# Attention and feed-forward block on one core: stacked scores operand replaced by masked 32-row heads

## The chip, the cores and the metric

One core of a Trainium2 chip runs the whole kernel. The time is device microseconds of one execution; the number that counts is the median of several runs.

## What is computed

The input x has 4 batches of 128 channels and 16 x 16 = 256 tokens. Per batch the reference normalises over channels, normalises again inside the attention, applies gamma and beta, and computes Q, K and V for 8 heads of 16 channels:

```
t = (t - mu) * rsqrt(var + EPS) * gamma + beta
t = t @ Wqkv.T + bqkv                      # per head: Q, K, V of 16 channels
A = softmax(Q @ K.T / 4);  O = (A @ V) @ Wproj.T + bproj
x = x + O
t = t + (layernorm(t) @ w_lora.T) @ W.T     # w_lora is dequantised from 4-bit codes
```

So there are 32 pairs of batch and head, each with a 256 x 256 score matrix. The softmax subtracts a maximum per query before the exponential. Everything is fp32.

## The kernel before

The kernel is written by hand, one program per engine, with semaphores between them. Each engine takes its instructions in the order of its program, so a waiting instruction holds back all that stand behind it.

Front, per batch: TensorE (PE) turns x so that tokens lie on partitions (`x_turn`), VectorE (DVE) takes mean and variance by `bn_stats` and normalises, PE turns back (`t_turn`), ScalarE (ACT) applies gamma and beta (L330), PE projects (`project`, L639; `values_of`, L648). Q and K are then split into a high part in fp32r (L337, L338) and a low part (L475), `hl`. SyncE (SP) copies these by DMA into `stk` (L240): four blocks of 16 rows, so that one fp32r matmul with 64 rows of product terms gives a score at nearly fp32 accuracy, with two more rows for the maximum. The remaining rows are filled with constants (L271, L311, L449).

Middle, in a loop over steps `s` with one head per step on each side: `max_scores(v)` (L674) computes Q K^T with queries on partitions into bank SM, DVE takes the maxima (L486), scales and splits them per group of four heads (L493, L495), PE turns them (L616), ACT copies them (L407) and SP sends them into the two spare rows of `stk` (L247). `LAG` = 11 steps later `exp_scores(v)` (L725) computes the transposed scores with the maximum already subtracted by these rows, and ACT takes the exponential (L415). `values(g)` (L738) multiplies with V, four heads at once in four column groups of the array; a column of ones in `vp` gives the sum for the division.

Tail, per batch: turn, division on DVE (L569, L571), turn, projection, residual, second norm by `bn_stats`, turn, feed-forward product (L774, L775), result (L550). The last batch has its own unrolled form in two halves (L581 to L603). GpSimd (POOL) meanwhile dequantises the 4-bit weight: 16 picks (L291), a tree of additions (L295), a scaling (L298).

Of the kernel before, what the change touches and what calls it, by code (L numbers as in the profile page):

```python
# [5 lines left out]
ALU = mybir.AluOpType  # L6
ACT = mybir.ActivationFunctionType
AX_X = mybir.AxisListType.X
F32 = mybir.dt.float32
F32R = mybir.dt.float32r  # L10
I32 = mybir.dt.int32
# [11 lines left out]
def metaformer_kernel(nc, x, gamma, beta, wqkv, bqkv, wproj, bproj, qidx, scales, wffn, out):  # L23
# [5 lines left out]

# [12 lines left out]
    TERMS = 4  # L42
    SROWS = TERMS * D
    MROWS = 2
    GH = 4
    NG = NH // GH
    NGRP = B * NG
    NB = B * NH
    NM, NX = 3, 2
    EARLY = 2  # L50
    LAG = 11
    TURN_MAX = 7
    DVE_FROM = NB
    BANKS = NX + NM
    NE = 12
    assert C == P and NT == 2 and D == 16 and T == 256
# [5 lines left out]
    with ExitStack() as ctx:  # L62
# [11 lines left out]
        xb = sb("xb", [P, B, T])  # L74
        ident = sb("ident", [P, P])
        gcol, bcol, bpcol = sb("gcol", [P, 1]), sb("bcol", [P, 1]), sb("bpcol", [P, 1])
        bvcol = sb("bvcol", [P, 1])
        bpv = sb("bpv", [P, 1])
        bqk = sb("bqk", [P, 2])
        wqkv_n = sb("wqkv_n", [P, 3, C])  # L80
        wproj_n, wffn_n = sb("wproj_n", [P, C]), sb("wffn_n", [P, C])
        wqk_t = sb("wqk_t", [P, 2, D, NH])
        wv_t = sb("wv_t", [P, NH, D])
        wx_t = sb("wx_t", [P, 2, C])
        wproj_t, wffn_t = wx_t[:, 0, :], wx_t[:, 1, :]
        qidx_i, qidx_f = sb("qidx_i", [P, C], I32), sb("qidx_f", [P, C])
        scale_s = sb("scale_s", [P, C // NF4_BLOCK])
        pick = sb("pick", [P, len(NF4), C])
        lora_s = sb("lora_s", [P, C // NF4_BLOCK, NF4_BLOCK])
        w2_t = sb("w2_t", [P, C])  # L90
        eps1, eps2 = sb("eps1", [P, 1]), sb("eps2", [P, 1])
        const = sb("const", [P, 2])
        st6 = sb("st6", [P, 2, B, NT, 6])
        mv = sb("mv", [P, 2, B, NT, 2])
        lnv = sb("lnv", [P, 2, B, NT])
        rstd = sb("rstd", [P, 2, B, NT])
        tn = sb("tn", [P, B, NT, C])
        tc = sb("tc", [P, B, T])
        KHI, KLO, QHI, QLO = range(4)
        hl = sb("hl", [P, B, 4, T], F32R)  # L100
        K, Q = 0, 1
        stk = sb("stk", [P, B, NH, 2, T], F32R)
        vp = sb("vp", [P, B, NT, NH, 32])
        mx = sb("mx", [P, 2, NT, GH])
        nm = sb("nm", [P, 2, NT, MROWS, GH], F32R)
        mt = sb("mt", [MROWS * GH, 2, T], F32R)
        ex = sb("ex", [P, NE, NT, T])
        os_ = sb("os_", [P, 2, NG, T])
        rden = sb("rden", [P, 2, NT, NH])
        on = sb("on", [P, 2, NT, NH, D])  # L110
        ot = sb("ot", [P, 2, T])
        t2n = sb("t2n", [P, 2, NT, C])
        t2c = sb("t2c", [P, 2, T])
        res = sb("res", [P, B, T])

        SE = pb("SE", [P, NX, NT * T])
        SM = pb("SM", [P, NM, NT * T])
        OB = pb("OB", [P, NG, T])
        TA = pb("TA", [P, 512])  # L120
        TB = pb("TB", [P, 512])

        def front(b):

            return (SE[:, 0, :], SE[:, 1, :], OB[:, :, :].rearrange("p g q -> p (g q)"), TA[:, :])[b]

        def qk_bank(b):

            return SM[:, b, :] if b < NM else TB[:, :]

        LAST_O, LAST_X1 = (TA[:, :], SM[:, 0, :]), (SM[:, 1, :], SM[:, 2, :])
        LAST_T2, LAST_F = (SE[:, 0, :], SE[:, 1, :]), (TB[:, :], OB[:, :, :].rearrange("p g q -> p (g q)"))

        def exp_bank(v):

            first = NB - LAG + 2
            if v < first:
                return SE[:, v % NX, :], (v - NX if v >= NX else None)  # L140
            i = (v - first) % BANKS
            before = v - BANKS if v - BANKS >= first else None
            if i < NM:
                return SM[:, i, :], before
            e = i - NM
            if before is None:
                before = max(w for w in range(first) if w % NX == e)
            return SE[:, e, :], before

        x_in = [sem(f"x_in{b}") for b in range(B)]
        wqkv_in, affine_in, bqk_in, bv_in = sem("wqkv_in"), sem("affine_in"), sem("bqk_in"), sem("bv_in")
        wproj_in, wffn_in, nf4_in, bproj_in = sem("wproj_in"), sem("wffn_in"), sem("nf4_in"), sem("bproj_in")
        ident_zero, ident_ok, eps_ok = sem("ident_zero"), sem("ident_ok"), sem("eps_ok")
        fill_act, const_ok = sem("fill_act"), sem("const_ok")
        fill_dve, fill_pool, pe_bpv, bpv_ok = sem("fill_dve"), sem("fill_pool"), sem("pe_bpv"), sem("bpv_ok")
        vones_ok, xb_ok = sem("vones_ok"), sem("xb_ok")
        nf4_step, lora_ok = sem("nf4_step"), sem("lora_ok")
        pe_w, w_ok, pe_w2, w2_ok, pe_wx, wx_ok = (sem(n) for n in ("pe_w", "w_ok", "pe_w2", "w2_ok", "pe_wx", "wx_ok"))
        pe_xt, bn1, mv1, ln1, r1, tn_ok = (sem(n) for n in ("pe_xt", "bn1", "mv1", "ln1", "r1", "tn_ok"))  # L160
        pe_tc, tc_ok, pe_qk, hi_ok, lo_ok = (sem(n) for n in ("pe_tc", "tc_ok", "pe_qk", "hi_ok", "lo_ok"))
        pe_v, v_ok = sem("pe_v"), sem("v_ok")
        stk_in = [sem(f"stk_in{b}") for b in range(B)]
        pe_max, max_ok, nmh_ok, nml_ok = sem("pe_max"), sem("max_ok"), sem("nmh_ok"), sem("nml_ok")
        pe_mt, mt_ok = sem("pe_mt"), sem("mt_ok")
        m_in = [sem("m_in0"), sem("m_in1")]
        pe_s, ex_ok, pe_av, os_ok = sem("pe_s"), sem("ex_ok"), sem("pe_av"), sem("os_ok")
        pe_on, rden_ok, on_ok, pe_ot, ot_ok = (sem(n) for n in ("pe_on", "rden_ok", "on_ok", "pe_ot", "ot_ok"))
        pe_x1, bn2, mv2, ln2, r2, t2n_ok = (sem(n) for n in ("pe_x1", "bn2", "mv2", "ln2", "r2", "t2n_ok"))
        pe_t2, t2c_ok, pe_f, res_ok = (sem(n) for n in ("pe_t2", "t2c_ok", "pe_f", "res_ok"))  # L170
        stored = sem("stored")

        (last_on, last_rden, last_norm, last_ot, last_otc, last_x1, last_bn, last_mv, last_ln, last_r, last_t2n,
         last_t2, last_t2c, last_f, last_res) = (sem("last_" + n) for n in (
             "on", "rden", "norm", "ot", "otc", "x1", "bn", "mv", "ln", "r", "t2n", "t2", "t2c", "f", "res"))

        def max_head(s):
            return s if s < NB else None

        def exp_head(s):
            return s - LAG if 0 <= s - LAG < NB else None

        def group(s, first):
            g, r = divmod(s - first, GH)
            return g if r == 0 and 0 <= g < NGRP else None

        def mt_group(s):

            return group(s, TURN_MAX)  # L190

        def nm_group(v):

            return group(v, GH)

        def av_group(s):

            return group(s, LAG + GH + 1)

        ON, OT, X1, NORM2, T2, FFN = 1, 3, 5, 6, 8, 10

        def tail(s, at):

            b, r = divmod(s - at - (LAG + NH + 1), NH)
            return b if r == 0 and 0 <= b < B - 1 else None

        LAST = NB + LAG + 1
        STEPS = LAST - NH + FFN + 1
        L = B - 1  # L210
        W2_STEP = LAG + NH + 4

# [3 lines left out]
        def _(sp):  # L216
            def store(b):
                sp.wait_ge(res_ok, b + 1)
                sp.dma_start(out_v[b], res[:, b, :]).then_inc(stored, 16)
# [4 lines left out]
            sp.dma_start(xs[:, 2, :], x_v[2]).then_inc(x_in[2], 16)  # L224
            sp.dma_start(xs[:, 3, :], x_v[3]).then_inc(x_in[3], 16)
            with nc.allow_non_contiguous_dma(reason="small vectors, one element per partition"):
                for part in (1, 0):
                    sp.dma_start(bqk[:, part:part + 1], bqkv.rearrange("(h p d a) -> p d h a", h=NH, p=3, a=1)[part]).then_inc(bqk_in, 16)
# [5 lines left out]
            def stack(b, blocks):  # L234

                for i in blocks:
                    parts, sem_, value = ((slice(KHI, QHI + 1, 2), hi_ok, 2 * b + 2), (slice(KLO, QHI + 1), lo_ok, 2 * b + 1),
# [4 lines left out]
            for b in range(B - 1):  # L242
                stack(b, range(TERMS))
            for g in range(NGRP):
# [3 lines left out]
                if g < 2:  # L248

                    stack(B - 1, range(2 * g, 2 * g + 2))  # L250
                if g == NGRP - 2:
                    store(0)
# [615 lines left out]
```

## Time and profile before

| | |
|---|---|
| time before, median of 3 runs | 88.12 us (87.96 to 88.37) |
| span of the profiled execution | 86.5 us |
| PE busy | 61.8 us, 71% of the span |
| weight loads busy | 49.1 us |
| DVE, ACT, POOL busy | 48.0, 41.5, 27.8 us |
| mean granted clock of TensorE | 0.878 |

### The profile page before, as it was taken

The numbers are of one execution on the slowest core, as the hardware profiler recorded it, in microseconds if no ns is written. First come the engines' busy times: TensorE is split into PE (matmuls) and PEld (weight loads), VectorE is DVE, ScalarE is ACT, GpSimd is POOL, SyncE is SP. The second block draws the span as 40 slices with busy tenths as digits, with TensorE's granted clock in tenths as the row PEclk, the third lists the DMA queues.
The fourth block names the chain that finished last, engine by engine and source line by source line (L and its number), as shares of the span: only waits on it lengthen the run. The fifth ranks groups of instructions, "written<-read, shape, count | busy, mean of one in ns | idle before, by whom it ended". The sixth has DMA issues, their size and how long they took to land.

```text
span 86.5 us, 1317 instructions
## 1 busy us (share of the span) xinstructions
PE 61.8 (71%) x439; PEld 49.1 (57%) x439; DVE 48.0 (56%) x134; ACT 41.5 (48%) x94; POOL 27.8 (32%) x36
## 2 busy tenths in 40 slices
PE   3998997700299409300793969899999989959970
PEld 3886776500399209200783656669675868627940
DVE  4599464400099926600183666869896577377550
ACT  6835299520035360100273666676958687440430
POOL 6999998988899810000000000000000000000000
PEclk9999999998555975555569999999999999999998
DMA  0941009999999999999999600000000100100102
GB/s 19 272 93 44 0 4 170 111 114 114 120 110 117 114 113 120 111 115 116 115 113 114 68 8 4 0 4 8 4 0 26 38 4 8 61 0 0 61 0 61
DMA packets 6837, 5.78 MB, mean 67 GB/s; under 512 B 1264, under 2 KB 6320, under 8 KB 6832
## 3 DMA queue, kind: packets, MB, share of 16 engines
q1 hardware_dynamic: 6480, 5.71, 52.1%
q8 instruction: 3, 0.05, 0.3%
q10 hardware_dynamic: 288, 0.00, 0.2%
q14 instruction: 2, 0.02, 0.1%
q0 software_dynamic: 64, 0.00, 0.1%
HBM read 0.92 MB, written 0.52 MB: 17 GB/s over the span
## 4 chain that ended last, share of the span: by engine, by line
PE 52%; DMA 19%; issue 10%; DVE 10%; ACT 5%; POOL 1%; POOLq 0%; ACTq 0%
DMA stk<-mt 19%; PE SE L725 8%; PE SM L674 7%; PE OB L738 6%; PE TA L616 6%; PE SM L639 4%; PE SE L616 3%; PE SM L616 3%; PE TB L616 3%; DVE mx L486 2%; PE TB L774 2%; DVE t2n L462 2%; PE TB L801 2%; PE TB L775 1%; ACT ex L415 1%
## 5 line engine op out<-in xcount | busy, mean ns | idle before, releaser
L486 DVE TENSOR_REDUCE mx<-SM 128x2 f32<-128x512 f32 x32 | 21.3, 687 | 22.0 <-PE SM L674 21.7
L674 PE MATMUL SM<-stk 128*128 128x256 f32 x64 | 17.4, 377 | 8.7 <-issue 8.7
L415 ACT ACTIVATE ex<-SE 128x512 f32<-128x512 f32 x26 | 15.0, 594 | 14.0 <-PE SE L725 13.5
L674 PEld LDWEIGHTS SM<-stk 128*128 128x128 f32 x64 | 12.7, 247 | 10.5 <-issue 9.0
L725 PE MATMUL SE<-stk 128*128 128x256 f32 x52 | 12.0, 316 | 8.3 <-DMA stk<-mt 8.3
L725 PEld LDWEIGHTS SE<-stk 128*128 128x128 f32 x52 | 8.8, 210 | 9.3 <-issue 8.0
L291 POOL TENSOR_SCALAR pick<-qidx_f 128x128 f32<-128x128 f32 x16 | 10.2, 642 | 1.2
L271 POOL MEMSET stk<- 64x2048 f32 x5 | 9.0, 1800 | 0.3
L738 PE MATMUL OB<-ex,vp 128*32 128x256 f32 x128 | 8.6, 385 | 0.7 <-ACT ex L415 0.7
L407 ACT ACTIVATE mt<-TA 8x256 fp32r<-8x256 f32 x8 | 2.9, 364 | 6.4 <-PE TA L616 6.4
L616 PE MATMUL SE<-ident 128*128 128x128 f32 x21 | 5.4, 330 | 0.0
L738 PEld LDWEIGHTS OB<-ex,vp 128*32 128x32 f32 x128 | 3.3, 109 | 3.3 <-ACT ex L415 1.1
L295 POOL TENSOR_TENSOR pick<-pick 128x1024 f32<-128x1024 f32 (+3 forms) x4 | 4.8, 1212 | 0.3
L639 PE MATMUL SM<-tc,wqk_t 128*128 128x256 f32 x12 | 4.8, 486 | 0.0
L616 PE MATMUL SM<-ident 128*128 128x128 f32 x13 | 3.5, 425 | 1.5 <-POOL ident L264 1.5
L475 DVE SCALAR_TENSOR_TENSOR hl<-SM,bqk,hl 128x256 fp32r<-128x256 f32 x6 | 2.6, 480 | 3.3 <-ACT hl L338 3.3
L415 ACT ACTIVATE ex<-SM 128x512 f32<-128x512 f32 x6 | 3.3, 588 | 1.6 <-PE SM L725 1.6
L616 PE MATMUL TA<-ident,nm 128*8 128x128 f32 x16 | 3.4, 295 | 1.0 <-DVE nm L495 0.5
L344 ACT ACTIVATE vp<-TA 128x256 f32<-128x256 f32 x1 | 0.4, 383 | 7.5 <-PE TA L648 7.5
L311 ACT ACTIVATE stk<-const 64x2048 fp32r<-64x2048 f32 x2 | 3.8, 1906 | 0.0
L616 PEld LDWEIGHTS SM<-ident 128*128 128x128 f32 x13 | 2.7, 226 | 1.5 <-POOL ident L264 1.5
L616 PEld LDWEIGHTS SE<-ident 128*128 128x128 f32 x21 | 3.2, 163 | 0.0
(137 smaller groups left out, 104.3 us busy)
## 6 DMA issues: line engine op xcount, KB each, us to landing
stk<-hl SPq DMA_DIRECT2D x16, 256.0 KB, 13.6
xs<-in_x_dram SPq DMA_DIRECT2D x4, 128.0 KB, 2.7
out_dram<-res SPq DMA_DIRECT2D x3, 128.0 KB, 1.7
wqkv_n<-in_L_conv_Wqkv_dram SPq DMA_DIRECT2D x1, 192.0 KB, 2.9
stk<-mt SPq DMA_DIRECT2D x8, 8.0 KB
out_dram<-res SPq DMA_DIRECT2D x2, 64.0 KB, 1.6
wproj_n<-in_L_conv_Wproj_dram SPq DMA_DIRECT2D x1, 64.0 KB, 2.3
wffn_n<-in_L_ffn_W_dram SPq DMA_DIRECT2D x1, 64.0 KB, 2.3
```

Of the source, the lines that this page charges most:

```text
L271: pool.memset(stk[SROWS:P, b, :, part, :].bitcast(F32), value).then_inc(fill_pool, 1)
L291: pool.tensor_scalar(pick[:, k, :], qidx_f[:, :], float(k), value, ALU.is_equal, ALU.mult).then_inc(nf4_step, 1)
L295: pool.tensor_tensor(pick[:, 0:half, :], pick[:, 0:half, :], pick[:, half:2 * half, :], ALU.add).then_inc(nf4_step, 1)
L311: act.activation(stk[SROWS:P, b, :, part, :], const[SROWS:P, which:which + 1].unsqueeze(2).to_broadcast([P - SROWS, NH, T]), ACT.Copy).the ...
L407: act.activation(mt[:, g % 2, :], TA[0:MROWS * GH, 0:T], ACT.Copy).then_inc(mt_ok, 1)
L415: act.activation(ex[:, v % NE, :, :].rearrange("p t q -> p (t q)"), exp_bank(v)[0], ACT.Exp, scale=float(D) ** -0.5).then_inc(ex_ok, 1)
L486: dve.tensor_reduce(mx[:, g % 2, :, v % GH], SM[:, v % NM, :].rearrange("p (t k) -> p t k", t=NT), AX_X, ALU.max).then_inc(max_ok, 1)
L616: return pe.transpose(dst, src, ident[:, :])
L639: last = pe.matmul(qk_bank(b)[:, i * T:(i + 1) * T], wqk_t[:, part, :, :].rearrange("c d h -> c (d h)"), tc[:, b, :], start=True, stop=True)
L674: last = pe.matmul(SM[:, v % NM, t * T:(t + 1) * T], stk[:, b, h, Q, t * P:(t + 1) * P], stk[:, b, h, K, :], start=True, stop=True)
L725: last = pe.matmul(bank[:, t * T:(t + 1) * T], stk[:, b, h, K, t * P:(t + 1) * P], stk[:, b, h, Q, :], start=True, stop=True)
L738: last = pe.matmul(OB[32 * i:32 * i + 32, gi, :], vp[:, b, t, GH * gi + i, :], ex[:, (GH * g + i) % NE, t, :], start=(t == 0), stop=(t == ...
```

## The change

Q and K are no longer split and stacked. The weights are copied with heads in order, so a projection gives head h in rows 16h to 16h + 15, and each 32-row group holds an even and an odd head. `K1[:, b, e]` and `Q2[:, b, e]` are copies with the heads of the other parity set to zero; in the cleared half, one row of K1 is 1 and the same row of Q2 takes minus the maximum. A score is an fp32 matmul with 32 rows in one row group of the array. A unit is two heads (two row groups); a step `s` interleaves the maxima of unit `s` with the exponentials of unit `(s - 4) ^ 1`, so that the four matmuls that follow one another lie in four different row groups. Batch 0's masked copies come from ACT (K1) and DVE (Q2), those of the others from POOL (`mask`).

The norms are computed with channels on partitions: a matmul with the centring matrix `cmat`, a square, a matmul with `jmat` (all 1/128), Ln, Exp. The maxima are turned by DVE in 32 x 32 blocks and sent by SP as four transfers per group of four heads, one row each. The division turns the attention output in 32 x 32 blocks (`block_turn`), takes the reciprocal, multiplies (on POOL, for the last batch on DVE) and turns back. The last batch is no longer split in halves. There are 20 steps with scores and a step counter that goes on to 24 for the tails. Of the dequantisation, six picks stand before POOL's loop and the rest in its step 2.

The diff, cut to its core:

```diff
+    LAG = 4
+        def exp_unit(s):
+            v = s - LAG
+            return v ^ 1 if 0 <= v < NU else None
...
+        def var_of(s): return at(s, -4, 4, B) if s >= 0 else None
+        def qk_of(s): return at(s, -3, 4, B) if s >= 0 else None
+        def v_of(s): return at(s, -2, 4, B) if s >= 0 else None
+        def xc_of(s): return at(s, -5, 4, B) if s >= 0 else None
+        def av_of(s): return at(s, LAG + 2, 2, NGRP)
+        def x1_of(s): return at(s, LAG + 5, 4, B)
+        def xc2_of(s): return at(s, LAG + 6, 4, B)
+        def y_of(s): return at(s, LAG + 7, 4, B)
+        WX_STEP, BPV_STEP, W2_STEP, W2C_STEP = 0, 1, 7, 8
...
-                    sp.dma_start(stk[i * D:(i + 1) * D, b, :, :, :].bitcast(F32), hl[:, b, parts, :].bitcast(F32)).then_inc(stk_in[b], 16)
+                for i in range(NR):
+                    sp.dma_start(Q2[32 * i + row:32 * i + row + 1, b, e, :], mxt[i::16, g % 2, :]).then_inc(m_in[g % 2], 16)
+                if g == 6:
+                    store(0)
...
+            def mask(b):
+                pool.wait_ge(kq_ok, b)
+                for e in range(2):
+                    pool.tensor_scalar(K1[:, b, e, :], kq[:, b % 2, 0, :], keep2[:, e:e + 1], kb2[:, e:e + 1],
+                                       ALU.mult, ALU.add).then_inc(k1_ok, 1)
+                    pool.tensor_scalar(Q2[:, b, e, :], kq[:, b % 2, 1, :], keep2[:, e:e + 1], qb2[:, e:e + 1],
+                                       ALU.mult, ALU.add).then_inc(q2_ok, 1)
+            picks(0, 6)
+            for s in range(END + 1):
+                b = qk_of(s - 1)
+                if b is not None:
+                    mask(b)
+                if s == 2:
+                    picks(6, len(NF4))
...
+                u = exp_unit(s)
+                if u is not None:
+                    for w in (2 * (s - LAG), 2 * (s - LAG) + 1):
+                        act.wait_ge(pe_s, w + 1)
+                        act.activation(ex[:, w % NE, :, :].rearrange("p t q -> p (t q)"), E[:, w % NX, :], ACT.Exp,
+                                       scale=float(D) ** -0.5).then_inc(ex_ok, 1)
...
+                b = x1_of(s)
+                if b is not None:
+                    block_turn(b)
+                bn = var_of(s - 1)
+                if bn is not None:
+                    norm1(bn)
+                if b is not None:
+                    turn_back(b)
...
+                if s < NU:
+                    maximum(2 * s)
+                    maximum(2 * s + 1)
+                    if s % 2:
+                        turn_maxima(s // 2)
...
+                    if n + 1 >= NM:
+                        pe.wait_ge(max_ok, n + 2 - NM)
+                    if (s - LAG) % 2 == 0:
+                        pe.wait_ge(m_in[gv % 2], 64 * (gv // 2 + 1))
+                    if w >= NX:
+                        pe.wait_ge(ex_ok, w + 2 - NX)
+                for t in range(NT):
+                    if u is not None:
+                        for k, i in enumerate(row_groups(u)):
+                            r = slice(32 * i, 32 * i + 32)
+                            last = pe.matmul(M[:, (n + k) % NM, t * T:(t + 1) * T], Q2[r, b, e, t * P:(t + 1) * P],
+                                             K1[r, b, e, :], start=True, stop=True)
+                    if v is not None:
+                        for k, i in enumerate(row_groups(v)):
+                            r = slice(32 * i, 32 * i + 32)
+                            last = pe.matmul(E[:, (w + k) % NX, t * T:(t + 1) * T], K1[r, bv, ev, t * P:(t + 1) * P],
+                                             Q2[r, bv, ev, :], start=True, stop=True)
...
+                if s == W2_STEP:
+                    pe.wait_ge(lora_ok, 1)
```

PE's order in a step is: scores, then the weight products, variance, Q and K, attention times V (`attend`), projection (`x1`), second centring, V, feed-forward, first centring, each where its schedule function names the step. There are three banks for maxima (`NM`) and two for exponentials (`NX`).

## Rows read from the trace of the kernel before

**Rows 1.** The page's slices: busy share of the DMA engines in tenths, 40 equal slices.

```profile
DMA  0941009999999999999999600000000100100102
```

**Rows 2.** The chain that ended last, in order of time: start us, us, what.

```profile
1.51 2.18 PE SM L616 x9
...
9.85 0.85 PE SM L639 x2
...
29.81 11.74 DMA stk<-mt
...
50.95 0.14 issue
51.08 0.47 PE SE L725 x2
...
51.80 0.24 PE SE L725 x2
52.03 1.00 PE OB L738 x16
...
75.69 0.60 ACT ex L415
...
84.19 0.29 DVE res L602
```

**Rows 3.** Busy time by stretch: length, engines' busy us (instructions), granted clock, DMA share, GB/s.

```profile
31.30:34.70 3.40, 2.38 (x12) 2.25 (x12) 1.54 (x5) 0.42 (x1) 0.00 (x0) 0.50 1.11 119
41.50:45.00 3.50, 3.31 (x16) 3.21 (x16) 1.92 (x5) 1.79 (x3) 0.00 (x0) 0.51 1.09 112
45.00:76.00 31.00, 27.89 (x265) 21.09 (x262) 20.99 (x58) 20.97 (x46) 0.00 (x0) 1.00 0.18 26
```

**Rows 4.** Groups by line and shape: count, then busy us, mean ns, idle before.

```profile
L486 DVE TENSOR_REDUCE mx<-SM 128x2 f32<-128x512 f32 x32 | 21.3, 687 | 22.0 <-PE SM L674 21.7
L291 POOL TENSOR_SCALAR pick<-qidx_f 128x128 f32<-128x128 f32 x16 | 10.2, 642 | 1.2
L738 PEld LDWEIGHTS OB<-ex,vp 128*32 128x32 f32 x128 | 3.3, 109 | 3.3 <-ACT ex L415 1.1
L571 DVE TENSOR_TENSOR on<-TA,rden 128x256 f32<-128x256 f32 x3 | 1.3, 425 | 0.1
L330 ACT ACTIVATE tc<-SE,bcol,gcol 128x256 f32<-128x256 f32 x2 | 1.1, 563 | 2.1 <-PE SE L616 2.1
L344 ACT ACTIVATE vp<-SE 128x256 f32<-128x256 f32 x2 | 0.8, 390 | 0.0
L569 DVE RECIPROCAL rden<-TA 128x16 f32<-128x16 f32 x3 | 0.8, 255 | 0.3 <-PE TA L616 0.3
L295 POOL TENSOR_TENSOR pick<-pick 128x256 f32<-128x256 f32 x1 | 0.7, 748 | 0.1
L639 PEld LDWEIGHTS TB<-tc,wqk_t 128*128 128x128 f32 x4 | 0.7, 189 | 1.0 <-issue 1.0
L288 POOL CAST qidx_f<-qidx_i 128x128 f32<-128x128 int32 x1 | 0.3, 289 | 0.1
```

**Rows 5.** Timelines of ACT and POOL: start us, us, engine, line, operation, count.

```profile
72.89 1.08 ACT L415 ACTIVATE ex<-SM 128x512 f32<-128x512 f32 x2 [0.51 <-PE SM L725]
...
13.55 11.34 POOL L291 TENSOR_SCALAR pick<-qidx_f 128x128 f32<-128x128 f32 x16
24.98 5.08 POOL L295 TENSOR_TENSOR pick<-pick 128x1024 f32<-128x1024 f32 x4
```

**Rows 6.** Transfers: issues to landing; ns on SyncE; last maxima's issue; 69.8 to 71.8 in slices.

```profile
stk<-hl SPq DMA_DIRECT2D x16, 256.0 KB, 13.6
...
L247 SPq DMA_DIRECT2D stk<-mt x8: 598/640/758, 29.8 to 69.8; - x8
...
69.81 0.63 SPq L247 DMA_DIRECT2D stk<-mt x1
...
GB/s 0 0 0 0 0 0 0 0 0 0 0 0 0 0 0 0 0 0 0 0 0 0 0 0 0 41 41 61 21 0 0 0 0 0 0 0 0 0 0 0
```

More of the change, by code:

```diff
@@ L297, in _, with picks @@
-            pool.wait_ge(nf4_step, n)
-            pool.tensor_tensor(lora_s[:, :, :], pick[:, 0, :].rearrange("o (j k) -> o j k", k=NF4_BLOCK),
-                               scale_s[:, :].unsqueeze(2).to_broadcast([P, C // NF4_BLOCK, NF4_BLOCK]),
-                               ALU.mult).then_inc(lora_ok, 1)
+            def picks(first, end):
+                for k in range(first, end):
+                    pool.tensor_scalar(pick[:, k, :], qidx_f[:, :], float(k), NF4[k], ALU.is_equal, ALU.mult).then_inc(nf4_step, 1)
@@ L644, in values_of @@
-            def values_of(b):
-                if b == B - 1:
-                    take(TA, v_ok, B)
-                for t in range(NT):
-                    last = pe.matmul(front(b)[:, t * C:(t + 1) * C], tc[:, b, t * P:(t + 1) * P],
-                                     wv_t[:, :, :].rearrange("c h d -> c (h d)"), start=True, stop=True)
-                last.then_inc(pe_v, 1)
             def keep_warm(n, dst):
@@ L673, in max_scores, with variance, project, values @@
+            def variance(b):
+                pe.wait_ge(sq1_ok, b + 1)
+                if b == 0:
+                    pe.wait_ge(jmat_ok, 1)
+                pe.matmul(XA[:, 1, :], jmat[:, :], sq1[:, b % 2, :], start=True, stop=True).then_inc(pe_var, 1)
+            def project(dst, b, part):
+                return pe.matmul(dst, w3_t[:, part, :, :].rearrange("c h d -> c (h d)"), xn[:, b, :], start=True, stop=True)
+            def values(b, bank):
                 for t in range(NT):
[L674 to L675 removed]
@@ L729, in values @@
-            def values(g):
-                b, gi = divmod(g, NG)
-                pe.wait_ge(ex_ok, GH * (g + 1))
-                if g == 0:
-                    pe.wait_ge(v_ok, B)
-                if g:
-                    pe.wait_ge(os_ok, g)
+            variance(0)
+            keep_warm(2, M[:, 0, 0:P])
+            pe.wait_ge(w_ok, 1)
+            pe.wait_ge(affine_in, 32)
+            for p in range(3):
+                last = pe.matmul(E[:, 1, p:p + 1], w3_t[:, p, :, :].rearrange("c h d -> c (h d)"), bcol[:, 0:1],
+                                 start=True, stop=True)
@@ L785, in _ @@
-                b = tail(s, OT)
-                if b is not None:
-                    pe.wait_ge(on_ok, b + 1)
-                    take(TA, ot_ok, b + 1)
-                    for t in range(NT):
-                        last = turn(TA[:, t * P:(t + 1) * P], on[:, b % 2, t, :, :].rearrange("p h d -> p (h d)"))
-                    last.then_inc(pe_ot, 1)
-                b = tail(s, X1)
+                    variance(b)
+                b = qk_of(s)
+                if b is not None:
+                    pe.wait_ge(xn_ok, b + 1)
+                    project(XA[:, 0, :], b, 1).then_inc(pe_k, 1)
+                    project(XA[:, 1, :], b, 0).then_inc(pe_q, 1)
@@ L793, in _ @@
+                g = av_of(s)
+                if g is not None:
+                    attend(g)
+                b = x1_of(s)
                 if b is not None:
                     pe.wait_ge(ot_ok, b + 1)
-                    pe.wait_ge(xb_ok, b + 1)
-                    take(TB, t2n_ok, NT * (b + 1))
-                    for t in range(NT):
-                        pe.matmul(TB[:, t * C:(t + 1) * C], xb[:, b, t * P:(t + 1) * P], ident[:, :],
-                                  is_transpose=True, start=True, stop=False)
-                        last = pe.matmul(TB[:, t * C:(t + 1) * C], ot[:, b % 2, t * P:(t + 1) * P], wproj_t,
-                                         start=False, stop=True)
```

892 lines of the change are left out of this document (330 added, 562 removed).

## The prediction

> **What bounds the kernel now.** I read the order: slices, chain of waits in time, busy time by stretch, groups by shape, timelines, transfers. The slices show the DMA engines full for 16 of 40 slices in the middle of the span [rows 1]; the chain of that time rests on a transfer of maxima that took 11.74 us [rows 2], because it queues behind sixteen copies of 256 KB each with a median landing of 13.6 us [rows 6]. Those copies build the stacked scores operand. After 45 us this is over: PE is busy 27.89 of 31 us at the upper clock [rows 3]. The last exponential starts at 75.69 and ends at 76.3, the last result ends at 84.48 (84.19 + 0.29) [rows 2], and the span is 86.5. So there are three stages: until 42 us waiting for copies (the long transfer ends at 41.55), 34.7 us of exponentials, 8.2 us of tail, then 2.0 us of store. The median of the runs is 88.12; 1.6 us lie around the span, and I keep them.
>
> **Removed.** The copies, fills, hi/lo splits and first-norm transposes. What they free is the start: the wait to 41.55. What is late next is the chain of the new front and, behind it, POOL.
>
> **Front.** All 256-column fp32 matmuls are two passes, 0.43 each at the lower clock (two in 0.85 [rows 2]), half of that at the upper. Ten warming turns instead of nine, from 1.51 at 0.24 each [rows 2], bring centring to 3.9; two passes and 0.3 of pipeline (an estimate from 0.23 at the upper clock, below), 5.1; square 0.39 [rows 4], 5.5. Variance 0.86 + 0.3, 6.7; Ln and Exp of 256 columns 0.39 each, 7.5. VectorE, however, runs the bias chain ahead of the norm: PE ends the variance's passes at 6.4, then two warming turns, 6.9, and then spends six weight loads of 0.21 on the three one-column products (0.107 at the upper clock, below), 8.2; three small VectorE operations of about 0.2 and handoffs, 8.95; norm 0.43 [rows 4], 9.4. Projections K and Q, 1.7, 11.1; the two masked K on ScalarE, 0.56 each [rows 4], lie under that of Q; the masked Q 0.3 + 0.43, 11.85; centring and values of other batches fill the gap, and the first scores start at **12.3**. Here the clock may rise; I take part of it as risen (range of this term 11.5 to 13).
>
> Steps 0 to 3 have maxima only. A step is scores 0.86 + 0.23 (two row groups, so eight passes two wide), then two maxima of 0.69. PE's next scores need only the first, so 1.9 is the floor. Step 0 adds two turns, the weights copy 0.43 ahead of the maxima and some lower clock: 3.1. Step 1 adds bias, norm 0.43 and a projection pair 0.86 that scores of step 2 stand behind: 3.0. Steps 2 and 3: 1.9 each. The first transfers: the 32-column transpose ends near 18.5 (0.69 for the last maximum, 0.2), four issues of 0.64 (median) on SyncE and then a landing about 0.8 after the last one's issue (one issued at 69.81 moves its bytes from 71.05 to 71.25, 1.44 after its start) [rows 6], so 3.4 us: 21.9. With handoffs and first maxima, step 4 starts at **22.5**.
>
> **A step with exponentials.** Two exponentials take 1.08 [rows 5], and both score banks are refilled together, so nothing overlaps them: free banks, 0.14 to PE [rows 2], score set, 0.03, exponentials. Before, a score matmul was one pass of 0.12 (two in 0.24 [rows 2]); now the set of a step (two heads of maxima, two of exponentials) is 8 fp32 matmuls, 16 passes. One wide they are 16 x 0.215 = 3.44; four wide 0.86. The trace shows no row groups. It shows column groups: 16 passes of the same size in 1.00 [rows 2]. A weight load is what differs: 32 columns 109 ns, 128 columns 189 ns [rows 4], 0.83 ns per column, so 0.107 for a 128-column load. If the four groups load side by side the set is 1.00; if loads pass one behind another, 16 x 0.107 = 1.71. I take 1.00, the nearest row. With 0.23 to its result (0.47 against 0.24 for the same two matmuls [rows 2]) a step is 0.14 + 1.23 + 0.03 + 1.08 = **2.48**. PE's other work (attend 1.00 every second step, and 3.9 us per batch: nine two-pass products of 0.43, of which Q, K and the feed-forward's two) lies under the exponentials up to 1.2 a step; over that go 0.4 (step 8), 0.6 (10), 0.15 (14 and 18), 1.3 together. The second norm's Ln and Exp, the key copy and squares lie on ScalarE under the 1.2 us of scores; without that cover each costs 0.4. VectorE has 1.4 of maxima a step and hides the rest, except in steps 9, 13 and 17: there its program puts the block transpose (0.69), reciprocal 0.26, POOL's multiply 0.75 and transpose back 0.43 ahead of that step's maxima, PE waits for the result, and the next scores stand behind PE and the maximum: 0.55 later each time, 1.65. VectorE's block transpose is in no row: from 0.43 (half the columns) to 1.4 (twice the reduce); I take 0.69, the row of the same 512 columns; four of them move the sum by -1 to +2.8.
>
> By the Trainium skill, TensorE: Matmul & The Clock Gate, Part 3, four row-packed matmuls of 512 columns gained 3.07 times; the set would then be 3.44 / 3.07 = 1.12 as an estimate, and the whole 1.5 to 2 us longer. No row here has row groups; the column groups gave 3.44.
>
> **POOL.** Its queue goes: six picks, masks of batch 1, ten picks, the adding tree, masks of batch 2. Masks of batch 1 wait for the key copy: qk of step 1 runs ahead of scores 2, so about 19.2. A mask operation (256 columns, multiply and add) is not in the trace: bounds 0.42 (two casts' columns, 0.29 for 128 with its fixed part once) and 1.3 (two picks of 0.64) [rows 4]; I take 1.0, nearer to the pick, which is the same instruction. Picks cost 11.34 / 16 = 0.71 each, the tree 5.08 [rows 5], scaling 0.4 (half of a 256-column addition, 0.75 [rows 4]). Scores 8 need two masks of batch 2: 19.2 + 4 + 7.1 + 5.1 + 0.4 + 2 = **37.8**. Without that wait step 8 would start at 22.5 + 4 x 2.48 = 32.4. So PE's waits for the dequantised weight in step 7 and then for the masks cost 5.4; behind them stand centring of batch 3 and scores 8, and so both other engines. PE is then idle for most of 5 us. After the wait of the kernel before it was granted 0.51 for 3.5 us although it was busy for 3.31 of them [rows 3]; some 2 us of such passes here take twice as long: I add 2.0 (none to 3.5). The later masks have some 3 us to spare.
>
> **Maxima.** SyncE issues 4 transfers a group, 2.6 us of its two steps (4.96); a group's maxima are turned 2.7 into its second step and used 7.4 after that step's start, so 3.4 fits with 1.2 over. store(0) stands ahead of group 7's transfers and its data are ready a step before.
>
> **Sum.** 37.8 + 12 x 2.48 (29.8) + excess 1.3 + stalls 1.65 + clock 2.0 = 72.6 for the end of exponentials. Tail: attend 1.23, transpose 0.69, reciprocal 0.26, multiply 0.43, back 0.43, projection 0.66, residual 0.43, centring 0.66, square 0.39, two products 1.09, Ln and Exp 0.78, multiply and add 0.86, thirteen handoffs 0.5: 8.4, the same as before's 8.2. Result 81.0, store 2.1 (one whole batch instead of halves; before 86.5 - 84.48 = 2.0), span 83.1, and 1.6 around: **84.7**. The front gains 19 (41.7 to 22.5), the exponentials lose 15 (34.7 to 50.1).
>
> **Rivals.**
> POOL's masks are cheap (0.45). Scores 8 then start at 34.5, the clock costs 1.0: 84.7 - 3.3 - 1.0 = 80.4. For: the cast row; against: the pick row [rows 4]. 18%. By the Trainium skill, GPSIMD Engine Reference, section 3.1, a body with few operations runs at 1.03 cycles per element; a mask would be 0.22 as an estimate, and this sum 1.4 shorter still. The pick, 5 ns per column in the trace, disagrees.
> Weight loads of row groups follow one another: a step is 0.14 + 1.71 + 0.23 + 0.03 + 1.08 = 3.2 and PE is the bound. Step 8 is still set by POOL (22.5 + 12.8 = 35.3), the clock costs 1: 84.7 + 12 x 0.72 - 1 = 92.3, slower. It decides against the change from a score set of about 1.3 us. For: one weight path carries 128-column loads that are four times those of the column groups; against: the 128 loads of the column groups, 109 ns each, are busy for 3.3 us and not for 14, so they lie side by side [rows 4]. 19%.
> The clock stays at the lower level: sets 2.0, attend 2.0, a step 4.1 with what no longer fits: 37.8 + 12 x 4.1 + 3 + tail 10 + 2.1 + 1.6 = 103.7, slower. For: at 0.50 a stretch with PE busy 2.38 of 3.40 stayed at 0.50; against: 27.89 of 31 stayed at 1.00 [rows 3], and here PE has about 25 of the 34 us of steps 8 to 19. 12%; half the time so, 94.
> The row groups do not run side by side at all: a step 3.44 + 1.48 = 4.9; step 4 at 26 + 16 x 4.9 + 3 + 8.4 + 2.1 + 1.6 = 119.5. Nothing for it but that no row shows them. 5%.
>
> **Numbers.** Forecast 46%, its own range 82 to 88.5 (masks 0.8 to 1.3, the clock's 0 to 3.5, the block transposes, the start). Range 78 to 97: it leaves out the fourth rival, most of the third and the cheapest end of the first. Half a percent (87.68 to 88.56) is about what can be told apart. Faster: 39 of the 46 and the first rival, 57%; same 5%; slower 38%.
>
> **What would show it.** Score matmuls of row groups starting in fours, sets a microsecond apart; PE waiting on POOL's dequantising and masks near 32 to 38; POOL mask operations of 1.0; first exponential at 23 to 24; 2.5 us between pairs of exponentials; granted clock 0.50 after the POOL wait and 1.00 after. It is wrong if sets take over 1.3, if step 8 does not wait, or if the tail is over 10 us.

## The result, and the profile after

The changed kernel runs in 80.75 us (79.58 to 80.87) against 88.04 (87.89 to 88.37) for the kernel before: a ratio of 0.915, 95% interval 0.898 to 0.932. The forecast was 84.7, the rival with cheap masks 80.4. Runs of these kernels differ in where the granted clock falls, so medians stand with their spread, and ratios, here and below, are to the kernel before, over the undisturbed runs.

The profiled execution, the fastest of the four, took 79.58 us; its span is 77.7. Its stages, against those of the kernel before: the scores of the first step with exponentials start at 21.98, where the wait for the stacked copies had ended at 41.55 [rows 2]; the last exponential ends at 65.44 (before: 76.3); the last result ends at 75.63 (before: 84.48).

Three rows of the page's slices (40 of 1.94 us each): POOL's busy share in tenths, the granted clock, and the DMA engines, where rows 1 had sixteen full slices.

```profile
POOL 4707940059988998920373022200033000300000
PEclk9999999955555999999999999999999999995555
DMA  1863000000000000000000000000102000010001
```

The copies are gone. In their place POOL is busy from slice 9 to slice 18, and the clock is down twice: from 15.3 to 25.6 us, in the first half of that stretch, and in the tail from 69.9.

The chain that ended last, as the profile infers it, in order of time (start us, us, what), from the first scores to the first scores of step 8:

```profile
9.83 1.06 PE M L532 x8
...
15.77 0.61 ACT kq L275
...
16.47 0.55 POOL K L215
...
18.72 0.64 POOL pick L209
...
25.92 2.36 POOL pick L230
...
31.04 0.40 POOL lora_s L233
31.44 0.54 POOL K L215
31.99 0.54 POOL Q L217
32.53 0.55 POOL K L215
33.07 0.05 issue
33.12 0.48 PE M L532 x2
```

It reads as one POOL program, without a gap, from the key copy of batch 1 to the score set of step 8, but its last link does not hold. It names the third mask of batch 2, which ends at 33.06. By the program (`k1_ok` and `q2_ok` at `g + 1`), step 8 needs only the first two, and these were ready at 32.53. What it also needs is the banks that the exponentials of step 7 free (`ex_ok`). The four operations at that place (start us, us, engine, line; in brackets the idle time before, and the releaser that the profile infers):

```profile
31.89 1.09 ACT L321 ACTIVATE ex<-E 128x512 f32<-128x512 f32 x2 [0.76 <-PE E L539]
31.97 0.55 POOL L217 TENSOR_SCALAR Q<-kq,keep,qb 128x256 f32<-128x256 f32 x1
32.51 0.55 POOL L215 TENSOR_SCALAR K<-kq,keep,kb 128x256 f32<-128x256 f32 x1
33.12 0.48 PE L532 MATMUL M<-K,Q 32*128 32x256 f32 x2 [0.48 <-POOL K L215]
```

The exponentials end at 32.98, and the scores start 0.14 later, as they do behind ScalarE elsewhere in this chain (44.82 to 44.95, step 12). Two profiles of the experiments confirm it. With the picks earlier, where these masks had long been done, PE waits the same 0.48, and the profile names ScalarE (first line); with turns in the tail, step 8 starts at 32.57, while the third mask still runs (second and third):

```profile
29.83 0.49 PE L532 MATMUL M<-K,Q 32*128 32x256 f32 x2 [0.48 <-ACT ex L321]
...
32.45 0.56 POOL L215 TENSOR_SCALAR K<-kq,keep,kb 128x256 f32<-128x256 f32 x1
32.57 0.55 PE L532 MATMUL M<-K,Q 32*128 32x256 f32 x2 [0.21 <-issue]
```

So in this profile step 8 was set by the front, slow at 0.50, and the four steps behind it (21.98 to 33.12), and POOL was ready 0.6 us sooner. Behind step 8 the chain goes through PE, ScalarE, VectorE and POOL's multiply in turn to the end of the exponentials, and the tail is one long dependence; a few pieces of the tail:

```profile
65.44 0.47 ACT ln L305
...
66.72 0.72 DVE zz L388
...
68.71 0.71 PE XB L598 x2
...
69.99 1.24 PE XB L602 x2
...
71.69 1.22 PE XB L610 x2
72.91 0.87 PE XB L611 x2
...
75.21 0.42 DVE res L443
```

Groups by line and shape (count, then busy us, mean ns, idle before), the operations that rows 4 had to stand in for:

```profile
L532 PE MATMUL M<-K,Q 32*128 32x256 f32 x128 | 21.0, 450 | 2.2 <-DVE mx L373 1.2 <-POOL K L215 0.5 <-ACT ex L321 0.3
L209 POOL TENSOR_SCALAR pick<-qidx_f 128x128 f32<-128x128 f32 x16 | 10.2, 642 | 1.2
L215 POOL TENSOR_SCALAR K<-kq,keep,kb 128x256 f32<-128x256 f32 x6 | 3.3, 554 | 7.3 <-ACT kq L275 7.3
L217 POOL TENSOR_SCALAR Q<-kq,keep,qb 128x256 f32<-128x256 f32 x6 | 3.3, 553 | 0.0
L388 DVE STREAM_TRANSPOSE zz<-OB 128x512 f32<-128x512 f32 x4 | 2.8, 711 | 1.5 <-PE OB L555 1.5
```

Busy time by stretch (columns as in rows 3; the engines are PE, its weight loads, VectorE, ScalarE, POOL):

```profile
15.30:20.00 4.70, 4.70 (x20) 3.12 (x20) 1.80 (x4) 0.98 (x2) 3.37 (x6) 0.50 0.01 1
...
25.60:33.10 7.50, 6.85 (x76) 4.22 (x77) 4.48 (x8) 4.91 (x11) 7.10 (x10) 1.00 0.01 3
33.10:65.40 32.30, 28.68 (x292) 16.96 (x292) 18.04 (x38) 17.54 (x36) 5.98 (x10) 1.00 0.04 11
...
69.90:77.70 7.80, 3.29 (x6) 1.67 (x6) 0.88 (x3) 1.27 (x3) 0.00 (x0) 0.50 0.05 17
```

Term by term, the sum of the prediction and what the profile gives:

| term | predicted | profile |
| --- | --- | --- |
| first scores start | 12.3 | 9.83 |
| step 4 starts | 22.5 | 21.98 |
| masks of batch 1 start | 19.2 | 16.47 |
| a mask operation | 1.0 | 0.55 |
| picks left, tree, scaling | 12.6 | 12.7 (18.72 to 31.44) |
| masks for step 8 ready, by POOL | 37.8 | 32.53 |
| step 8 starts | 37.8 | 33.12, behind ScalarE |
| step 8 to the last exponential's end | 34.75, of it clock 2.0 | 32.32 |
| tail to the result's end | 8.4 | 10.19 |
| store; time around the span | 2.1; 1.6 | 2.07; 1.88 |

The differences from the start of step 8 on are -4.68, -2.43, +1.79 and +0.25, together the 5.1 us between 84.7 and 79.58.

### The profile page after: what moved, and what is told of

It is laid out like the page before. It is cut to its first block, busy times and chain, and to the rows that moved or that the text cites. A ratio compares the mean times of both kernels' runs of the same rounds, so it can differ in the third digit from the quotient of the medians.

```text
span 77.7 us, 1369 instructions
## 1 busy us (share of the span) xinstructions
PE 62.6 (81%) x497; PEld 38.6 (50%) x497; DVE 37.0 (48%) x85; ACT 32.5 (42%) x66; POOL 28.7 (37%) x48
## 2 busy tenths in 40 slices
DMA packets 3374, 1.57 MB, mean 20 GB/s; under 512 B 1576, under 2 KB 3368, under 8 KB 3368
## 4 chain that ended last, share of the span: by engine, by line
PE 48%; POOL 22%; DVE 14%; issue 7%; ACT 6%; POOLq 0%; DVEq 0%
PE M L532 11%; POOL pick L209 8%; PE OB L555 7%; POOL pick L230 6%; PE E L539 5%; PE XB L602 4%; DVE zz L388 4%; PE M L453 3%; PE XB L598 3%; PE XA L476 3%; POOL K L215 3%; DVE mx L373 3%; ACT ex L321 2%; POOL Q L217 2%; DVE ot L397 2%
## 5 line engine op out<-in xcount | busy, mean ns | idle before, releaser
L373 DVE TENSOR_REDUCE mx<-M 128x2 f32<-128x512 f32 x32 | 20.5, 683 | 12.3 <-PE M L532 12.2
L321 ACT ACTIVATE ex<-E 128x512 f32<-128x512 f32 x32 | 17.4, 595 | 15.9 <-PE E L539 15.9
L532 PE MATMUL M<-K,Q 32*128 32x256 f32 x128 | 21.0, 450 | 2.2 <-DVE mx L373 1.2
L539 PE MATMUL E<-Q,K 32*128 32x256 f32 x128 | 19.1, 417 | 0.4 <-ACT ex L321 0.3
L532 PEld LDWEIGHTS M<-K,Q 32*128 32x128 f32 x128 | 13.0, 210 | 8.7 <-issue 3.8
L539 PEld LDWEIGHTS E<-Q,K 32*128 32x128 f32 x128 | 11.5, 193 | 2.1 <-issue 1.3
L209 POOL TENSOR_SCALAR pick<-qidx_f 128x128 f32<-128x128 f32 x16 | 10.2, 642 | 1.2
L215 POOL TENSOR_SCALAR K<-kq,keep,kb 128x256 f32<-128x256 f32 x6 | 3.3, 554 | 7.3 <-ACT kq L275 7.3
L453 PE MATMUL M<-ident 128*128 128x128 f32 x16 | 3.4, 371 | 1.5 <-POOL ident L197 1.5
L476 PE MATMUL XA<-xn,w_t 128*128 128x256 f32 x12 | 3.5, 417 | 1.2 <-DVE xn L345 1.2
L602 PE MATMUL XB<-x,cmat 128*128 128x256 f32 x8 | 3.3, 502 | 0.6 <-DVE x L431 0.6
```

Of the source, the lines that this page charges most:

```text
L209: pool.tensor_scalar(pick[:, k, :], qidx_f[:, :], float(k), NF4[k], ALU.is_equal, ALU.mult).then_inc(nf4_step, 1)
L215: pool.tensor_scalar(K1[:, b, e, :], kq[:, b % 2, 0, :], keep2[:, e:e + 1], kb2[:, e:e + 1], ALU.mult, ALU.add).then_inc(k1_ok, 1)
L321: act.activation(ex[:, w % NE, :, :].rearrange("p t q -> p (t q)"), E[:, w % NX, :], ACT.Exp, scale=float(D) ** -0.5).then_inc(ex_ok, 1)
L373: dve.tensor_reduce(mx[:, g % 2, :].rearrange("p (t i) -> p i t", t=NT)[:, i], M[:, n % NM, :].rearrange("p (t k) -> p t k", t=NT), AX_X, ...
L453: return pe.transpose(dst, src, ident[:, :])
L476: return pe.matmul(dst, w3_t[:, part, :, :].rearrange("c h d -> c (h d)"), xn[:, b, :], start=True, stop=True)
```

## Experiments

All times are medians, with the lowest and highest run. "Step" and "set" are as in the prediction: a set is the 16 score passes of one step, timed from its first start to its result.

**The changed kernel again**, six runs beside the experiments.

> The changed kernel itself, beside the others on the same chip. Its four runs so far gave 79.58 to 80.87 us; I expect 79.5 to 81. If the early rise of the clock (granted 1.00 from 5.08 us in its trace) is what makes the runs differ, a profile of about 81 us has a later rise or a longer stretch at 0.50 ahead of 26 us.

Measured: 79.92 (79.54 to 82.06), ratio 0.913 (0.907 to 0.919). The runs fall near 79.55 (three), 80.3 (one) and 82.05 (two). The profiled one, of 79.54, repeats the profile above (step 8 at 33.08, last exponential's end at 65.40). A run of 82.05 was not profiled; the mean granted clock speaks against a longer stretch at 0.50 as its cause, since it was 0.907 there and 0.878 to 0.885 in the runs of 79.54 to 80.27.

**Row groups taken away.** The two interleaved units are put on the same row groups, so that passes run two wide instead of four.

```
-            return v ^ 1 if 0 <= v < NU else None
+            return v if 0 <= v < NU else None
...
-            return 4 * g + 2 * ((i // 2) ^ 1) + i % 2
+            return 4 * g + i
```

> The exponentials' unit of a step takes the same two row groups as the maxima's unit, all else is the same. Theory (the four matmuls of a set run side by side because they lie in four row groups): a set of 16 passes goes two wide, 8 x 0.215 = 1.72 + 0.29 = 2.0 instead of 1.15, a step 3.3 instead of 2.45, and the twelve steps in which both kinds stand (4 to 15) cost 0.86 each, 10.3 us: 90 to 92 us. Rival (the set is bound by its 16 weight loads or by its issue, whatever their rows): sets stay at 1.15 and the time within 1 us of the changed kernel.

Measured: 94.67 (85.99 to 100.42), with no run in the 90 to 92 that was expected. A set took 2.00 at the upper clock, as expected, but 3.78 in steps 4 to 8 of the profiled run, whose clock stayed at 0.50 from 14.96 to 52.51. The row groups work; their price was blurred by the clock, so the same edit was made once more below, in a kernel whose clock holds.

**Masks twice.** Each mask operation is issued a second time, into a buffer that nobody reads, which makes a mask cost 1.1, near the 1.0 of the prediction.

```
+                    pool.tensor_scalar(spare[:, 4 * b + 2 * e, :], kq[:, b % 2, 0, :], keep2[:, e:e + 1], kb2[:, e:e + 1],
+                                       ALU.mult, ALU.add).then_inc(spare_ok, 1)
...
+                    pool.tensor_scalar(spare[:, 4 * b + 2 * e + 1, :], kq[:, b % 2, 1, :], keep2[:, e:e + 1], qb2[:, e:e + 1],
+                                       ALU.mult, ALU.add).then_inc(spare_ok, 1)
```

> Every mask operation of POOL runs once more into a buffer that nobody reads, so a mask costs 1.1 us, about the 1.0 that the prediction put in. Theory (the prediction's POOL chain was right and its price was wrong): scores of step 8 wait for six more operations of 0.55, 3.3 us, and start at 36.4 instead of 33.1; with the rise of the clock not lost the time is 83.5 to 84.5, with the 2 us that the prediction added for a clock of 0.50 after the wait it is 85.5 to 86.5. Rival (POOL is hidden anyhow, and the chain only passes through it): under 81.5.

Measured: 86.78 (83.95 to 92.31); the two near 84.0 give a ratio of 0.962 (0.954 to 0.970), the others, 89.45 and 92.31, were not profiled. PE's timeline around step 8, and the stretch behind it:

```profile
33.77 0.80 PE L581 MATMUL XB<-wx_t,lora_s 128*128 128x128 f32 x2 [5.16 <-POOL lora_s L239]
35.97 0.80 PE L538 MATMUL M<-K,Q 32*128 32x256 f32 x2 [0.55 <-issue]
```

```profile
33.10:40.00 6.90, 5.68 (x29) 3.36 (x33) 1.78 (x4) 1.79 (x4) 4.83 (x10) 0.51 0.01 1
```

This is the stage that the prediction described: PE waits 5.16 and 0.55 for POOL, step 8 starts at 35.97, the clock is at 0.51 behind it though PE is busy for 5.68 of 6.90, and step 8 to step 9 takes 4.78 where it takes 2.93 at the upper clock, a charge of 1.85 against the 2.0 of the sum. With masks at that price the forecast would have been right to 0.7 us, in part by luck: step 8 starts 1.8 earlier than the sum's 37.8, and the tail, again at the lower clock, takes 10.19, 1.8 longer than its 8.4. The two masks that step 8 needs end at 35.86, 3.3 us after the 32.53 of the changed kernel, as six more operations of 0.55 make it; the 36.4 that was expected had been counted from 33.12.

**POOL's picks earlier.** Of sixteen picks, eight move from between the masks of the two batches to ahead of the first masks, where POOL idles 5.78 us in the changed kernel; two stay.

```
-            picks(0, 6)
+            picks(0, 14)
...
-                    picks(6, len(NF4))
+                    picks(14, len(NF4))
```

> Fourteen of the sixteen picks stand ahead of POOL's loop instead of six, in the time that POOL waits for the key copy (10.7 to 16.5 us); the dequantised weight and the masks of batch 2 are ready 5.7 us earlier. The chain of the changed kernel runs through POOL from 16.5 to 33.1, 22% of the span, yet PE waited only 0.48 us for a mask ahead of step 8. Theory (the wait is the worth, not the share of the chain): 0.3 to 0.6 us faster than the changed kernel. Rival (the share of the chain is the worth): 3 to 5 us faster.

Measured: 80.86 (77.09 to 85.10). The times decide between neither of the two expectations: one run of six, of 77.09, is 2.5 faster than the fastest of the changed kernel, the others lie at 79.56 and above. In the profile, step 8 follows step 7 without a wait for POOL, at 29.83 instead of 33.12. These 3.3 us are not POOL's alone. The clock did not fall in front here, so step 4 starts at 19.73 instead of 21.98, with the same front; and with the picks where they were, POOL would have held a step 8 that comes so early until 32.6 (as in the kernels with turns in the tail, and with picks put back, below). But the gain did not reach the end in this run. The profiled run, of 80.79, was granted 0.50 from 56.98 to 67.22 and gave it back in steps 18 and 19, whose sets took 2.08:

```profile
PEclk9999999999999999999999999999955555985555
```

**Turns that hold the clock.** The kernel has a helper that issues TensorE transposes of the identity into a bank that is free. Three places, alone and together: the tail (16 turns after the last attend, 4 after each of the last x1 and centring), the front (8 and 5 in steps 0 and 1), and both with the early picks.

```
+                if g == NGRP - 1:
+                    keep_warm(16, M[:, 0, 0:P])
...
+                if s < 2:
+                    keep_warm((8, 5)[s], E[:, 0, 0:P])
...
+                    if b == L:
+                        keep_warm(4, M[:, 0, 0:P])
```

> Warming turns in the tail of the last batch: 16 after its attention, 4 after its projection, 4 after its second centring, where PE only waits. In the changed kernel the tail took 10.2 us instead of the 8.4 of the prediction; the granted clock is 0.50 from 69.9 us. Theory (the clock alone makes the difference): centring, products and projection at the upper clock, 1.4 to 1.8 us faster than the changed kernel, tail 8.4 to 8.8. Rival (the difference is the order of VectorE, which stores the batch before first): within 0.4 us of it.

Measured for the tail: 79.18 (78.34 to 79.49), ratio 0.901 (0.893 to 0.908). Two lines of PE's timeline, in the tail of the changed kernel and in that with the turns:

```profile
69.99 1.22 PE L602 MATMUL XB<-x,cmat 128*128 128x256 f32 x2 [0.58 <-DVE x L431]
...
71.69 1.22 PE L610 MATMUL XB<-x,w2c_t 128*128 128x256 f32 x2 [0.47 <-ACT sq L314]
```

```profile
70.86 0.70 PE L606 MATMUL XB<-x,cmat 128*128 128x256 f32 x2
...
72.03 0.70 PE L616 MATMUL XB<-x,w2c_t 128*128 128x256 f32 x2
```

The same two passes go from 1.22 to 0.70, and the last exponential's end to the result takes 66.32 to 75.05, 8.7 instead of 10.2. Of these 1.5 us the profiled run gave 0.9 back ahead of the tail: its clock was down from 32.86 to 36.28, behind a wait of 3.0 for POOL at step 8.

> Warming turns where PE waits in steps 0 and 1 (8 and 5 of them), so that the clock does not fall near 15 us. In the changed kernel's profile it was 0.50 from 15.3 to 25.6. Theory (POOL sets the start of step 8 whatever the front does, as the prediction had it): step 4 starts 2.2 us earlier, near 19.8, step 8 stays within 0.4 us of 33.1, PE waits about 3 us there and not 0.5, and the time is not better than 79.5; where the clock then falls behind the wait it is about 82. Rival (the front's clock is worth what its passes lose): 2.2 us faster, 77.3.

Measured for the front: 81.01 (80.66 to 83.26), no faster. Step 4 started 1.4 earlier, at 20.56, and step 8 at 33.49, behind a wait of 3.0 for POOL. A faster front is swallowed: POOL's chain, whose first mask the turns even put off to 17.33 from 16.47, now sets step 8. Here the clock did not fall behind that wait, as it had behind the same 3.0 in the kernel with the tail's turns; it fell from 61.76 to 65.17.

> Fourteen picks ahead of POOL's loop, and the warming turns of the front and of the tail. Theory (POOL's chain, then the clock of the tail, are what is left over): step 8 starts near 29.8 instead of 33.1, the tail takes 8.6 instead of 10.2: 79.5 - 3.3 - 1.6 = 74.6. If the clock still falls near 57 us, as in a profile of the kernel with early picks alone, 3 us more. Rival (picks early give nothing beyond the 0.5 us of PE's visible wait): 77.5 to 78.

Measured for all three: 77.03 (74.34 to 81.24). Four runs of eight lie between 74.3 and 74.9; the profiled one, of 79.45, again has the clock at 0.50 from 57.27 to 67.51 and sets of 2.08 in steps 18 and 19. So the last batches' steps were the place that was left.

**Turns in those steps too.** To that kernel, 7 turns ahead of x1 of batches 1 and 2, where PE stalls for the block transposes, and 3 behind the feed-forward product of batches 0 to 2.

```
+                    if 1 <= b < L:
+                        pe.wait_ge(v_ok, B)
+                        keep_warm(7, XA[:, 0, 0:P])
...
+                    if b < L:
+                        pe.wait_ge(v_ok, B)
+                        keep_warm(3, XA[:, 0, 0:P])
```

> The kernel before this one (fourteen early picks, warm front and tail) with 7 warming turns also ahead of the projections of batches 1 and 2 (steps 13 and 17) and 3 behind the feed-forward products (steps 11, 15, 19), where PE waits for VectorE or ScalarE. Theory (the falls of the clock in the middle follow such waits): the same best time, 74.6, and no run near 77.5 or above. Rival (turns do not hold the clock): the same spread as the kernel before this one. They could cost up to 0.2 us each where they stand ahead of work, 0.8 in all.

Measured: 75.14 (74.69 to 75.78), ratio 0.856 (0.850 to 0.862). The clock of the profiled run, by slices, and its exponentials by stretch:

```profile
PEclk9999999999999999999999999999999999999999
```

```profile
29.70:62.00 32.30, 31.15 (x315) 19.58 (x315) 18.10 (x39) 17.69 (x37) 5.50 (x9) 1.00 0.04 11
```

PE is busy 31.15 of 32.30 where it was 28.68; the difference is the 23 turns of that stretch, at 0.107 each. The clock never falls before the store, and the spread is 1.1 us instead of 6.9. The turns cost what they take from the steps: the fastest runs are 0.35 above those of the kernel without them. This kernel is the ground for the last three runs; the first two change one thing each, the third the order of the front.

**Row groups taken away, clock held.** The edit of the second experiment.

> The kernel with early picks, held clock in front, middle and tail (75.1 us, e9), with the two interleaved units of steps 4 to 15 put on the same row groups, so that a set of 16 score passes runs two wide instead of four wide. My theory (the four row groups run side by side): a set in steps 4 to 15 takes 2.00 instead of 1.13, a step 3.2 instead of 2.45, and 12 steps add 12 x 0.75 = 9.0, so about 84 us, now without a fall of the clock to blur it. Rival (the row groups make no difference, what e1 lost was the clock): sets stay at 1.1 to 1.3 and the time at 75 to 76 us.

Measured: 83.97 (83.54 to 84.33), 8.8 above; the clock stayed up. PE's timeline at the start of step 6 (first fence), and of step 7 in the kernel with four row groups (second):

```profile
26.84 0.70 PE L532 MATMUL M<-K,Q 32*128 32x256 f32 x4 [0.17 <-ACT ex L321]
27.35 0.62 PE L539 MATMUL E<-Q,K 32*128 32x256 f32 x4
27.78 0.63 PE L532 MATMUL M<-K,Q 32*128 32x256 f32 x4
28.21 0.63 PE L539 MATMUL E<-Q,K 32*128 32x256 f32 x4
```

```profile
27.30 0.48 PE L532 MATMUL M<-K,Q 32*128 32x256 f32 x2
27.31 0.48 PE L539 MATMUL E<-Q,K 32*128 32x256 f32 x2
27.62 0.38 PE L532 MATMUL M<-K,Q 32*128 32x256 f32 x2
27.63 0.38 PE L539 MATMUL E<-Q,K 32*128 32x256 f32 x2
```

Above, the M matmuls go ahead of the E matmuls and after the first 0.51 a new block of four starts every 0.43; below, M and E start together, and the next block of four starts 0.32 later (0.21 later in the blocks after these, as in the step's whole of 1.14). A set is 2.00 against 1.14, and twelve steps lose 8.8 us: that is what four row groups abreast, instead of two, are worth here.

**Picks put back, clock held.** `picks(0, 6)` and `picks(6, len(NF4))` again. Eight picks move; two stood between the masks all along, so ten stand there again.

> The same kernel (e9, 75.1 us) with ten of POOL's sixteen picks put back between the masks of the two batches, where the changed kernel has them, so that POOL's chain is 3.3 us longer ahead of step 8 and nothing else differs. My theory (POOL's chain sets the start of step 8): step 8's first mask product waits 2.5 to 3.5 us for POOL and starts at about 33.1 instead of 29.8, and the time is 75.1 + 3.3 = 78.4 us, up to 2 more where the clock falls behind the wait. Rival (the chain is hidden, e3 and e6 gained by the clock alone): 75 to 75.6 us.

Measured: 78.94 (78.81 to 80.36), 3.8 above. PE's waits, from 25 to 70 us (us in total, times, longest):

```profile
PE XB L577 <- POOL lora_s L233: 3.1, 1, 3.1
```

Step 8 starts at 32.59 instead of 29.77, 2.8 later, and step 8 to step 9 takes 4.41 instead of 2.93, 1.5 more, because the clock is at 0.51 for 3.4 us behind the wait. The sum, 4.3, is the difference of the two profiled runs (79.00 and 74.69). So POOL's chain is worth 2.8 us at step 8 when the front is fast, and the clock behind it 1.5.

**Weights copied later.** VectorE's copy of the projection weights goes behind the first maxima, the projected bias from step 1 to step 3, and the turns in front are cut to 3.

```
-        WX_STEP, BPV_STEP, W2_STEP, W2C_STEP = 0, 1, 7, 8
+        WX_STEP, BPV_STEP, W2_STEP, W2C_STEP = 0, 3, 7, 8
...
-                if s < 2:
-                    keep_warm((8, 5)[s], E[:, 0, 0:P])
+                if s == 1:
+                    keep_warm(3, E[:, 0, 0:P])
```

> The same kernel (e9, 75.1 us) with VectorE's copy of the weights moved behind the first maxima, the projected bias two steps later, and only three turns that hold the clock, in step 1. My theory (the front is set by TensorE's order and the copies ahead of the first maxima): step 1's scores 0.5 and the next batch's queries about 1.3 earlier, 0.9 to 1.2 us less in the end: 73.9 to 74.2 us. Rival (the small transfers of the first maxima set step 4): step 4 stays within 0.4 of 19.7 and the time within 0.4 of 75.1. A second rival: with fewer turns the clock falls in front, and the time is 76 to 77 us.

Measured: 74.15 (73.52 to 75.56), ratio 0.844 (0.838 to 0.849), the fastest of all. Step 1's scores start at 11.66 instead of 12.50, step 4 at 18.69 instead of 19.68, and the last exponential ends at 60.96 instead of 61.96: once POOL is out of the way, a microsecond in front is a microsecond at the end.

## Why the prediction missed

The direction held, and so did much of the mechanism: the copies go, and steps of 2.5 follow. That POOL's chain sets step 8 did not hold in the profile after. The forecast gain was 3.4 us, the measured one 7.3. Point by point:

**POOL: the step that failed.** The sum has POOL's masks for step 8 ready at 37.8, and PE waiting for them. They were ready at 32.53, and PE did not wait for them: step 8 started at 33.12, behind ScalarE and a front that was late by its clock. That is one of the signs of being wrong that the prediction named, "if step 8 does not wait", and the start is near the 32.4 that it gave for the case without that wait. Two parts of the term were mis-sized, by about 2.7 us each. The mask operation was put at 1.0, "nearer to the pick, which is the same instruction"; it took 0.55, so the six ahead of step 8 took 3.3 with their gaps instead of 6.0. The pick has 128 columns and takes 0.64, the mask 256 columns and takes 0.55, so the name of the instruction said little; the cast, 0.29 for 128 columns, which the prediction had as its lower neighbour [rows 4], was the better guide (twice 0.29 is 0.58). The other part is the start of the masks, 16.47 instead of 19.2. It comes from the first scores, 9.83 instead of 12.3, because the clock was at 1.00 from about 5 us and the prediction priced most of the front at the lower level.

The masks-twice run shows that with a dear mask PE does wait for POOL, and the clock does fall behind that wait. The rival with cheap masks (0.45, 80.4 us) had the price nearly right. That its time lies near 79.58 is in part luck: it still lets POOL set step 8, at 34.5 against 33.12, and charges 1.0 for a clock that did not fall there, while its tail is 1.8 too short.

By the Trainium skill, GPSIMD Engine Reference, section 3.1, the mask was estimated at 0.22; the trace has 0.55, and the measurement decides.

**The clock.** The charge of 2.0 was tied to a long wait of PE. It came to 1.85 behind a wait of 5.2 and to 1.5 behind one of 3.1; in the profile after PE does not wait for POOL there, and there is no charge. The prediction did not see that the clock could fall elsewhere: in the front at 15.3 (step 8 at 33.12 against 29.83 in the kernel with early picks, whose front kept its clock; but with the picks where they were, POOL's chain would have held step 8 until 32.6, so only 0.5 of the 3.3 us counts), in the tail, and, once POOL's chain is short, in the last steps. What decides between these places from run to run was not found: of three kernels with a wait of about 3.0 behind step 7, the clock fell behind it in two.

**Score sets and row groups.** Predicted 1.00 + 0.23, measured 1.15 to the result at the upper clock, and steps that carry little else 2.45 to 2.48 against 2.48. What PE's other work added in steps 8, 10, 14 and 18 was 0.48, 0.70, 0.26 and 0.24 above 2.45, together 1.7 against 1.3. The rival of serial loads falls: four groups side by side, at twice the rate of two (held-clock run). By the Trainium skill, TensorE: Matmul & The Clock Gate, Part 3, the set was estimated at 1.12 without the time to its result, so 1.35 with it; the trace has 1.15, and here four groups give 3.44 / (1.15 - 0.23) = 3.7, an estimate from the prediction's 16 x 0.215.

**x1 stalls and the block transpose.** The three stalls were 0.55 each; in the profile they are 0.83, 0.40 and 0.34, together 1.57 against 1.65. The block transpose took 711 ns (taken as 0.69), turning back 446 (0.43).

**The tail.** 8.4 was right for the upper clock: with the turns it took 8.7. The profile after has 10.2, since the clock was 0.50 from 69.9. The criterion "wrong if the tail is over 10 us" was met, by that alone.

**Front, store, rest.** Step 4 at 21.98 against 22.5 hides two errors that cancel: the scores began 2.5 earlier, and steps 0 to 3 lost 2 of it again at 0.50 (with the same front and the clock up, step 4 starts at 19.73 in the kernel with early picks). Store 2.07 and 1.88 around stood.

## What to carry to other kernels

Where a change moves the bound from one engine to another's program order, price that program operation by operation, and give an unseen operation the row nearest in what it streams, not the one with its name. Hold a releaser that the profile infers against the count that the program waits for: the wait of 0.48 that it put down to POOL was ScalarE's. And a path that nobody waits for can be close behind: POOL was ready only 0.6 us ahead of step 8, and held it up by 2.8 once the front was fast. Ask of each path how late it would be if the other were gone. Where the clock moves, hold it first (in the kernel that did, three edits came out within 0.6 us of what was expected of them), then measure edits one at a time.

## What the runs showed of the hardware

Transposes of the identity, put where PE would wait, kept the granted clock up. In the tail it fell in all six profiles of kernels without turns there, and in none of the six with them did it fall ahead of the result (in one it was still down as the tail began); in front it fell near 15 us in three of six without, and in none of six with them. In the kernel with turns in front, middle and tail it was 1.00 from 5.0 to 73.3 us. The time of the changed kernel, without turns, spread over 2.5 us (79.54 to 82.06), that of the kernel with early picks over 8 us. On POOL, a multiply and add of 256 fp32 columns took 554 ns and a compare and multiply of 128 took 642.
